# Two-layer language-model tower, last stage: attention outputs kept turned, channel mix two batches behind

**Trace summary.** One profiled execution on the slowest core, in us unless ns is written; L12 is line 12 of the kernel. 1 busy time (PEld: TensorE's weight loads), 2 busy tenths in 40 slices (PEclk: granted clock), 3 DMA queues, 4 the chain that ended last, 5 costly groups with the idle time before them and its releaser, 6 DMA issues. The chain is left out here.

```text
span 3819.1 us, 108934 instructions
## 1 busy us (share of the span) xinstructions
PE 3245.4 (85%) x38931; PEld 2570.4 (67%) x38931; DVE 2787.5 (73%) x6392; ACT 2185.5 (57%) x3298; POOL 512.6 (13%) x985
## 2 busy tenths in 40 slices
PE   1799999997998887888799999972999999999997
PEld 1465656555887775776677777762777777777775
DVE  8577777776667999788799999977555555555553
ACT  1688888886556776788444444431444444444443
POOL 1000000000002676000000000000122212221221
PEclk6899999999999999999899999995999999999998
DMA  2111111113777887888666666641223222222231
GB/s 69 47 49 49 44 49 49 49 43 112 256 255 253 320 321 286 309 322 321 219 214 220 223 215 216 217 175 48 88 82 98 83 86 96 82 91 90 82 99 34
DMA packets 191454, 569.34 MB, mean 149 GB/s; under 512 B 21793, under 2 KB 60066, under 8 KB 191394
## 3 DMA queue, kind: packets, MB, share of 16 engines
q1 hardware_dynamic: 191394, 568.55, 42.6%
HBM read 278.01 MB, written 290.46 MB: 149 GB/s over the span
## 5 line engine op out<-in xcount | busy, mean ns | idle before, releaser
L741 ACT ACTIVATE a_e<-a0ps_scores 128x768 f32<-128x768 f32 x512 | 386.8, 807 | 64.5 <-PE a0ps_scores L628 59.6
L896 PE MATMUL pps_ps<-p_xhl,w_upT_hi 128*128 128x256 f16 x1536 | 258.2, 275 | 64.1 <-DVE p_xhl L911 63.9
L896 PE MATMUL sps_ps<-s_xhl,w_upT_hi 128*128 128x256 f16 x1536 | 256.5, 274 | 60.0 <-DVE s_xhl L911 60.0
L1347 PE MATMUL dps_down<-w_downT_hi,d_ohl 128*128 128x256 f16 x1536 | 264.0, 274 | 15.2 <-DVE d_ohl L1473 15.2
L896 PE MATMUL gps<-g_xhl,w_gateT_hi 128*128 128x256 f16 x1536 | 255.0, 274 | 13.6 <-DVE g_xhl L911 13.6
L1136 POOL TENSOR_TENSOR s_gs<-s_gi,s_sq 128x1536 int32<-128x1536 int32 x64 | 221.2, 3457 | 103.7 <-DVE s_sq L1115 103.7
L643 PE MATMUL a0ps_values<-a_e,a_xv 128*32 128x256 f32 (+1 forms) x4096 | 220.8, 333 | 0.2 <-ACT a_e L741 0.2
L896 PEld LDWEIGHTS pps_ps<-p_xhl,w_upT_hi 128*128 128x128 f16 x1536 | 146.1, 98 | 98.3 <-ACT p_ui L1209 49.1
L896 PE MATMUL pps_ps<-p_xhl,w_upT_lo 128*128 128x256 f16 x768 | 210.6, 274 | 0.0
L1347 PE MATMUL dps_down<-w_downT_lo,d_ohl 128*128 128x256 f16 x768 | 210.4, 274 | 0.0
L896 PE MATMUL gps<-g_xhl,w_gateT_lo 128*128 128x256 f16 x768 | 210.1, 274 | 0.0
(11 more groups left out here) (288 smaller groups left out, 8678.1 us busy)
## 6 DMA issues: line engine op xcount, KB each, us to landing
gate_dram<-g_gate SPq DMA_DIRECT2D x64, 768.0 KB, 3.6
s_gate<-gate_dram SPq DMA_DIRECT2D x64, 768.0 KB, 4.9
gated_dram<-s_gs SPq DMA_DIRECT2D x64, 768.0 KB, 3.6
p_gs<-gated_dram SPq DMA_DIRECT2D x64, 768.0 KB, 5.0
prod_dram<-p_prod SPq DMA_DIRECT2D x64, 768.0 KB, 3.7
d_prod<-prod_dram SPq DMA_DIRECT2D x64, 768.0 KB, 5.8
kv_dram<-d_kv SPq DMA_DIRECT2D x64, 768.0 KB, 3.7
b_kv<-kv_dram SPq DMA_DIRECT2D x64, 768.0 KB, 4.6
```

The costliest lines, as they stand in the source:

```text
L741: a.activation(e[:, n % 4], psS[:, 2 * pr:2 * pr + 2, 0:384], ACT.Exp, scale=ATT_SCALE).then_inc(S["exp_ready"], 1)
L896: ins = mm(out[:, t], w[:, dh, t * P:(t + 1) * P], x[:, dh, :], start=n == 0, stop=n == 3 * DH - 1)
L1347: ins = mm(psD[:, u, kt, :], ohl[:, u, part, t, cols], w[:, t, :], start=n == 0, stop=n == 3 * FT - 1)
```

**Old kernel.**

| what | value |
|---|---|
| time, median of 3 runs | 3814.27 us (3813.31 to 3820.47) |
| the profiled execution: its time, its span | 3820.88 us, 3819.1 us |
| the last stage in the trace, about | 2650 to 3819 us |
| 3056 to 3234 us (178 us): busy PE, DVE, ACT, POOL | 164.28, 101.74, 81.07, 36.25 us |
| granted TensorE clock in that stretch | 1.00 |
| DMA share and rate there | 0.27, 88 GB/s |

**Computes.**

```python
def attn(x, Wq, Wk, Wv, Wo, w_score):          # H = 16 heads of HD = 16, TOP_K = 64
    q, k, v = proj(Wq), proj(Wk), proj(Wv)      # [b, h, t, d]
    _, top_idx = top_k(einsum('bhtd,d->bht', k, w_score), 64)
    k_sparse, v_sparse = k[top_idx], v[top_idx] # 64 rows for each batch and head
    attn = softmax(einsum('bhtd,bhkd->bhtk', q, k_sparse) * HD ** -0.5)
    out = einsum('bhtk,bhkd->bhtd', attn, v_sparse)
    return einsum('btd,ed->bte', out.transpose(0, 2, 1, 3).reshape(b, t, d), Wo)

def ffn(x, W_r, W_k, W_v, mu_r, mu_k):          # channel mix
    x_prev = concatenate([zeros, x[:, :-1]], axis=1)
    xr = mu_r * x + (1 - mu_r) * x_prev
    xk = mu_k * x + (1 - mu_k) * x_prev
    return sigmoid(xr @ W_r.T) * (square(relu(xk @ W_k.T)) @ W_v.T)

h = h + attn(layernorm(h), ...)
h = h + ffn(layernorm(h), ...)
```

**Modification.** The last stage alone is changed.

- The exponentials times values stay with channels in rows: `back`, `oT_copied`, `attention_turned` and `attention_copied` are gone. `head_sum` now has a column for each of a head's 16 rows, so that the sums come out in the layout of the outputs. One reciprocal of 512 columns from PSUM and one product give `aT`.
- The channel mix runs two batches behind the attention and the layer norm before it one behind, with the orders of the bodies given anew. `h3` has four buffers, `sel` two, and the loop covers four batches instead of two.
- The guess and the three Newton rounds give way to one GpSimd power of -0.5 on 2 columns.
- The masking of the gathered keys moves from VectorE (one product) to ScalarE (two scaled copies). The two exponentials are split by columns, and `values` waits for each half by itself.

The diff, cut; of the new bodies only the added lines are shown:

```diff
--- before.py
+++ after.py
...
-        oT = tmp("oT", [P, 3 * T])
-        rec = tmp("rec", [P, KT, DH, 4, 2])
-        an = tmp("an", [P, KT, H, HD])
+        rec = tmp("rec", [P, DH * T])
         aT = tmp("aT", [P, DH, T])
-        h3 = tmp("h3", [P, 2, KT, D])
+        h3 = tmp("h3", [P, DEEP, KT, D])
         x4 = tmp("x4", [P, KT, D])
...
         psK = own.enter_context(nc.psum_tensor("bps_keys", [P, 512], F32))
-        psM = own.enter_context(nc.psum_tensor("bps_misc", [P, 2, T], F32))
+        psO = own.enter_context(nc.psum_tensor("bps_values", [P, 512], F32))
+        psD = own.enter_context(nc.psum_tensor("bps_sums", [P, 512], F32))
         psF = own.enter_context(nc.psum_tensor("bps_ffn", [P, 2, T], F32))
-        psT = own.enter_context(nc.psum_tensor("bps_turned", [P, 4, P], F32))
...
                 def values(at):
                     u = at.slot
-                    wait(pe, S["e_ready"], at.count(2, 2))
                     wait(pe, S["vv_ready"], at.count(1, 1))
+                    wait(pe, S["h3_ready"], at.count(1))
                     for hg in range(DH):
+                        wait(pe, S["e_ready"], at.count(DH, hg + 1))
                         for s in range(4):
-                            mm(psS[32 * s:32 * s + 32, 0, hg * T:(hg + 1) * T], vv[:, u, 4 * hg + s].rearrange("p h d -> p (h d)"),
+                            mm(psO[32 * s:32 * s + 32, hg * T:(hg + 1) * T], vv[:, u, 4 * hg + s].rearrange("p h d -> p (h d)"),
                                e[:, s, hg * T:(hg + 1) * T], start=True, stop=True, skip_group_check=True)
                         for s in range(4):
-                            ins = mm(psS[32 * s:32 * s + 32, 1, 0:T], head_sum[:, hg, :], e[:, s, hg * T:(hg + 1) * T],
-                                     start=hg == 0, stop=hg == 1, skip_group_check=True)
+                            ins = mm(psD[32 * s:32 * s + 32, hg * T:(hg + 1) * T], head_sum[:].rearrange("p h d -> p (h d)"),
+                                     e[:, s, hg * T:(hg + 1) * T], start=True, stop=True, skip_group_check=True)
                     ins.then_inc(S["valued"], 1)
-
-                def back(at):
-                    wait(pe, S["oT_ready"], at.count(1, 1))
-                    wait(pe, S["h3_ready"], at.count(1))
-                    for hg in range(DH):
-                        for kt in range(KT):
-                            turn(psM[:, kt, hg * P:(hg + 1) * P], oT[:, hg * T + kt * P:hg * T + (kt + 1) * P], G.ident[:])
-                    for kt in range(KT):
-                        ins = turn(psT[:, 1 + kt, :], oT[:, 2 * T + kt * P:2 * T + (kt + 1) * P], G.ident[:])
-                    ins.then_inc(S["back_turned"], 1)
-
-                def attention_turned(at):
-                    wait(pe, S["an_ready"], at.count(1, 1))
-                    for dh in range(DH):
-                        for kt in range(KT):
-                            ins = turn(psM[:, dh, kt * P:(kt + 1) * P],
-                                       an[:, kt, 8 * dh:8 * dh + 8].rearrange("p h d -> p (h d)"), G.ident[:])
-                    ins.then_inc(S["an_turned"], 1)
 
                 def attention_out(at):
                     wait(pe, S["aT_ready"], at.count(1, 1))
                     for kt in range(KT):
                         for dh in range(DH):
-                            ins = mm(psM[:, kt], aT[:, dh, kt * P:(kt + 1) * P], G.woT[:, dh, :], start=dh == 0, stop=dh == 1)
+                            ins = mm(psO[:, kt * D:(kt + 1) * D], aT[:, dh, kt * P:(kt + 1) * P], G.woT[:, dh, :],
+                                     start=dh == 0, stop=dh == 1)
                     ins.then_inc(S["o_summed"], 1)
...
+                    near = around(at)
+                    if 0 in near:
+                        scores_less_largest(at)
+                    if 1 in near:
+                        gather_keys(near[1])
+                    if -2 in near:
+                        receptance(near[-2])
+                    if 0 in near:
+                        values(at)
+                    if -2 in near:
+                        keys(near[-2])
+                    if 1 in near:
+                        gather_values(near[1])
+                        scores(near[1])
+                    if -2 in near:
+                        mixed(near[-2])
+                    if 0 in near:
+                        attention_out(at)
+                    if 1 in near:
+                        largest_turned(near[1])
+                    if -1 in near:
+                        x4_turned(near[-1])
...
+                def kept_keys(at):
+                    u = at.slot
+                    wait(act, S["k_summed"], at.count(1, 1))
+                    wait(act, S["less_summed"], at.count(1, -1))
+                    src = psK[:, 0:T].rearrange("p (g j h) -> p g j h", g=DH, h=2)
+                    a.activation(kbd[:, u, :, :, 0], src[:, :, :, 0], ACT.Copy, scale=parity[:, 0, 0:1])
+                    a.activation(kbd[:, u, :, :, 1], src[:, :, :, 1], ACT.Copy, scale=parity[:, 0, 1:2]).then_inc(S["kbd_ready"], 1)
...
-                def exps(at, i):
+                    a.copy(mxT[:], psD[:, 0:P]).then_inc(S["mxT_ready"], 1)
+
+                def exps(at):
                     wait(act, S["less_summed"], at.count(1, 1))
                     wait(act, S["valued"], at.count(1))
-                    a.activation(e[:, 2 * i:2 * i + 2, :], psS[:, 2 * i:2 * i + 2, :], ACT.Exp, scale=ATT_SCALE).then_inc(S["e_ready"], 1)
-
-                def oT_copied(at):
-                    wait(act, S["valued"], at.count(1, 1))
-                    wait(act, S["back_turned"], at.count(1))
-                    a.copy(oT[:], psS[:, 0:2, :].rearrange("p b x -> p (b x)")[:, 0:3 * T]).then_inc(S["oT_ready"], 1)
-
-                def attention_copied(at):
-                    wait(act, S["an_turned"], at.count(1, 1))
-                    wait(act, S["o_summed"], at.count(1))
-                    a.copy(aT[:], psM[:]).then_inc(S["aT_ready"], 1)
+                    for hg in range(DH):
+                        cols = slice(hg * T, (hg + 1) * T)
+                        a.activation(e[:, :, cols], psS[:, :, cols], ACT.Exp, scale=ATT_SCALE).then_inc(S["e_ready"], 1)
...
+                    near = around(at)
+                    if -2 in near:
+                        x4_copied(near[-2])
+                        shifted(near[-2], 0)
+                        shifted(near[-2], 1)
+                    if 0 in near:
+                        exps(at)
+                    if 1 in near:
+                        kept_keys(near[1])
+                    if -2 in near:
+                        squashed(near[-2])
+                        rectified(near[-2])
+                        squares(near[-2])
+                    if 1 in near:
+                        kept_values(near[1])
+                        largest_copied(near[1])
...
+                def root(at):
+                    wait(pool, S["var_ready"], at.count(1, 1))
+                    g.tensor_tensor(norm.y[:, 0:KT], norm.var[:, 0:KT], power[:], ALU.pow).then_inc(S["root_ready"], 1)
+
...
+                    g.tensor_tensor(res[:, at.slot], rv[:], h3[:, at.off % DEEP], ALU.add).then_inc(S["res_ready"], 1)
+
+                def body(at):
+                    near = around(at)
+                    if -1 in near:
+                        root(near[-1])
+                    if -3 in near:
+                        result(near[-3])
+
+                steps.after(g.memset(power[:], -0.5))
+                over_four(pool, body, [steps])
+                for n in range(NB, NB + 3):
+                    body(At(n))
...
                 def normalised(at):
-                    wait(dve, S["back_turned"], at.count(1, 1))
-                    wait(dve, S["an_turned"], at.count(1))
-                    steps.after(v.reciprocal(rec[:].rearrange("p k g s h -> p k s g h"),
-                                             psT[:, 1:3].rearrange("p k (s x) -> p k s x", x=32)[:, :, :, 0:4].rearrange(
-                                                 "p k s (g h) -> p k s g h", h=2)))
-                    v.tensor_tensor(an[:].rearrange("p k h d -> p (k h) d"), psM[:].rearrange("p k (h d) -> p (k h) d", d=HD),
-                                    rec[:].rearrange("p k g s h -> p (k g s h)").unsqueeze(2).broadcast_to([P, KT * H, HD]),
-                                    ALU.mult).then_inc(S["an_ready"], 1)
+                    wait(dve, S["valued"], at.count(1, 1))
+                    wait(dve, S["o_summed"], at.count(1))
+                    steps.after(v.reciprocal(rec[:], psD[:]))
+                    v.tensor_tensor(flat(aT[:]), psO[:], rec[:], ALU.mult).then_inc(S["aT_ready"], 1)
 
                 def residual(at):
                     u = at.slot
                     wait(dve, S["o_summed"], at.count(1, 1))
                     dve.wait_ge(S[f"h2_in{u}"], at.half(16, 16))
 
```

(184 more changed lines are left out.)

40 lines of the change are left out of this document (16 added, 24 removed).

**Predicted.** The last stage was taken as bound by TensorE: 2.5 us less a batch, 17.8 to about 15.3 us, over some 62 batches is 155 us; less 6 us at the end, about 150 us net, so 3664 us, range 3638 to 3715.

**After the run.** The edit saved 3.1% of the run time.

The changed kernel took 3699.26 us (median of 4 runs, 3695.46 to 3699.66), against 3815.07 us before: 115.8 us less, a ratio of 0.9692 with a 95% interval of 0.968 to 0.9703. Its profiled execution took 3695.46 us, with a span of 3693.5 us.

A forecast was written before the change was run, and what follows sets the result against it.

The forecast's parts named there:

- The period: Time of one batch in the last stage: forecast to fall by 2.5 us, from 17.8 to about 15.3 us.
- the end: After the last batches: the deeper lag leaves one more channel mix, estimated at 6 us from matmuls of 1.97 us three times.
- 0.78, 0.9, 0.65 and 0.3 us: TensorE's savings a batch: first turn of outputs; second turn with idle time; wait for rv; part of wait for largest scores.
- the second group of turns: TensorE's second turn of the outputs before the keys: with the idle time behind it, about 0.9 of 1.02 us saved.
- The turns: Turns of the outputs on TensorE, removed: 0.78 us for the first, about 0.9 us for the second with its idle time.
- The reciprocal of 512 columns: Added on VectorE: about 3.35 us at 6.25 ns a column, hidden behind TensorE with about 1 us of slack.
- ScalarE, which was forecast to lose more than it gains: The masks moved to ScalarE were claimed to fit, as it loses more copies than it gains; no time given.
- The power on GpSimd: GpSimd's power, priced by no row; at some 6 us or more the period would pass 18 us, time about 3850 us.
- The fear that it would hold VectorE: Strongest way to a slower kernel: a slow power holds VectorE before the reciprocal, about 3850 us; chance of slower 0.04.

**Why the prediction was right, and where its terms missed.**

The forecast was 3664 us in a range of 3638 to 3715 us, faster; the kernel took 3699.26 us, against 3815.07 us before (ratio 0.9692, 0.968 to 0.9703). The direction and the reason held. Two terms of the sum were off and one term was missing. The period gave 22 us and the end about 10 us more than forecast, and the loop of four batches, which the forecast left out, took some 60 us back. So the errors partly cancelled, and that the number came within 35 us is in part luck.

**The main cause.** The last stage was bound by TensorE and still is, and the change took work and waits off it. Before, 10 batches filled 178 us with 164.3 us of TensorE busy: 16.43 us of work and 1.37 us of idle time in each. The idle time was three waits, by the trace of before over the same 178 us (total us, times, longest):

```profile
PE bps_ffn L1792 <- DVE b_rv L2043: 6.4, 10, 0.7
PE bps_ffn L1807 <- ACT b_th L1907: 3.8, 10, 0.4
PE bps_scores L1739 <- ACT b_mxT L1874: 3.6, 10, 0.4
```

With the change and a loop of two batches for TensorE, 164 of 164 us are busy and a batch takes 14.95 us: 1.48 us of work less and no idle time. That version took 3639.15 us, 176.7 us less than before. The 60.1 us from there to the changed kernel are what its loop of four batches gives back. In the order of before the power alone takes away the first of the three waits. That the new order of the work takes away the other two is read from the trace, where they are gone; no run put the lag of one batch back by itself.

**The period, forecast 15.3 us.** Undisturbed batches take 14.95 us: 2.85 us saved in each and not 2.5. Its terms (0.78, 0.9, 0.65 and 0.3 us) come to 2.63 us and were rounded down to 2.5. The idle parts in them (0.65 and 0.3 us, and the 0.42 us behind the second group of turns) come to the 1.37 us that went; the other 0.2 us is in the work, sized at 1.26 and measured at 1.48 us. Over 62 batches the 0.35 us are 22 us too little gain.

**The turns.** That the turns removed from TensorE show in full was right. Ten turns put back, as many as the change removed, made each batch 1.10 us longer and the kernel 70.3 us slower. The forecast allowed about 1.7 us for them with the idle time behind the second group. The rest of the 1.48 us of work is 0.4 us. Before, the two groups of turns took 0.78 and 0.60 us, 0.3 us more than ten in a row, for their starts and ends; the last 0.1 us was not isolated.

**The reciprocal of 512 columns, forecast 3.35 us and hidden with about 1 us of slack.** It took 3358 ns, and it is hidden: with half of it left out (1758 ns) the time was 3638.42 us against 3639.15 us. The estimate from reciprocals of 16 and 48 columns, 6.25 ns a column, held to 0.01 us. The Trainium skill, "VectorE: DVE Perf Modes", section "Walkthrough: the 8-slice pipeline in each mode", says that the reciprocal runs as an iterative divide in hardware with a repeat count of 8. The traces agree in that it is dear, 6.25 ns for each column where the product of 512 columns took 692 ns, 1.35 ns each; no run shows the repeat count itself. VectorE was forecast busy for some 13 us of a batch and was busy for 12.4 us. ScalarE, which was forecast to lose more than it gains, went from 8.1 to 7.2 us of each batch.

**The power on GpSimd, which no row priced.** It took 0.96 us on the mean. The fear that it would hold VectorE did not come true: VectorE waited 0.2 us for it. What the forecast did not see is how much the change rests on it. In the kernel before the power alone saved 44.7 us, the wait of 0.65 us ahead of the turn of x4. In the new order the Newton rounds in its place cost 98.3 us, since VectorE waits 2.82 us for them and the long reciprocal stands behind that wait. With the guess (0.5 us) and the longer wait (2.6 us) VectorE is held 3.1 us longer and the period grows by 1.47 us, so VectorE had some 1.6 us of slack, an estimate from these rows, where the forecast found about 1 us.

**The end, forecast 6 us longer.** It became shorter. From the scores of the last batch to the end of the span it was 3769.83 to 3819.1 us before, 49.3 us, and 3648.07 to 3693.5 us after, 45.4 us. The extra channel mix is there, but it runs beside the last attention, and the shorter chain of the attention (no two turns and copies) gives more than it takes. That term was off by about 10 us, against the forecast.

**The loop, the term that was missing.** The forecast did not mention that the loop covers four batches instead of two, and so put its cost at nothing. Each of 13 returns to the loop's start leaves TensorE idle for up to 3.2 us with nothing waited for, 37.1 us in all. Behind 10 of them the granted clock falls to 0.50 for a while, and a batch like the one at 3028.42 us takes 16.51 instead of 14.95 us; behind the other three the clock stays at 1.00 and TensorE stands idle once more, 2.1 us in all. With TensorE's loop alone set back to two batches, all other engines unchanged, the kernel took 3639.15 instead of 3699.26 us, and the packets of the instruction queue fell from 174 to 36. The same edit the other way, a loop of four in the kernel before, cost 48.9 us and raised them from 37 to 175. So it is shown from both sides that the length of TensorE's loop is the cause.

The gap goes with a fetch of instructions: each of the 13 gaps has exactly one packet of the instruction queue in it, in the kernel before with a loop of four one starts within 0.7 us of the start of each gap, and with the loop of two there is neither a gap nor a packet from 2800 to 3500 us. The packet of the gap looked at took some 1.4 of 3.0 us; what the rest of the gap goes to is not shown. The Trainium skill, "Runtime: NRT & Kernel Launch", section "Instruction fetch mechanics", says that TensorE's instruction memory holds 2048 instructions and is refilled in blocks of 16 KiB (256 instructions), and that a taken branch whose target is not in the current window of 2 pages forces a fetch before execution goes on. The traces agree in the size of the blocks: the loop of four has 138 packets more than the loop of two and they carry 2.26 MB more, 16.4 KB each. They agree in the fetch at the return too. By the Trainium skill's 256 instructions a block the loop of four has some 2560 instructions and the loop of two 1280, one above the 2048 and one below; that is an estimate, from 109 packets in 700 us, which are 10 for each round of 64.2 us. The records of matmuls and weight loads alone, waits and other instructions not counted, are about 1960 for four batches and 980 for two (2040 and 1020 in the order of before). The window of 2 pages, 512 instructions, is not what TensorE shows here, since the loop of two is longer than that and was not fetched again.

The sum with the measured terms, by the spans of the two profiled executions: the first batch's subtraction of the largest scores started 2.6 us earlier, the 63 batches from there to the last one's took 119.2 us less (173.4 us from the shorter period, less 54.2 us for the returns of the loop), and the end 3.9 us less; together 125.7 us, against 125.6 us between the spans. The span of before belongs to an execution 5.8 us above its median, that of after to one 3.8 us below, which makes up the difference to 115.8 us.

**What to carry to other kernels.**

When one engine is busy for 92% of a stage, write its time in a batch as work plus idle time, and hide what is added beside it: here 1.48 us of work and 1.37 us of idle time went, and a reciprocal of 3.36 us on another engine cost nothing. A loop that is unrolled further for buffer reasons has to be priced for each engine by itself: four batches were wanted for four buffers that TensorE never touches, and with its loop at two the kernel was 60 us faster. A part of a change may be worth 45 us alone and 98 us within the rest, so its price is taken in the order in which it will run.

**What the runs showed of the hardware that was not expected.**

- A loop of TensorE with about 1960 to 2040 records of matmuls and weight loads stalled at each return, up to 3.2 us in one order and 2.6 us in the other, with one packet of the instruction queue in each of the 13 gaps of the first, and about 10 packets in each round. Loops of 980 to 1020 records showed no stall.
- Behind 10 of the 13 gaps the granted clock was 0.72 to 0.74 in the next 6.2 us, after 1.00 ahead of the gap; behind three, with gaps of 2.56, 2.69 and 2.88 us, it stayed at 1.00.
- A GpSimd power on 2 columns took 0.96 us, and 0.70 us in the order of before, against twelve steps of 0.20 us, 3.2 us with their gaps, for the three Newton rounds.
- The first product of a Newton round on GpSimd took 281 ns on the mean in the new order and 196 ns before. Its cause was not looked into.
